# Turning normalised rows by DMA instead of on TensorE, with sums, loads and bias additions moved

## The chip, the cores and the metric

One Trainium2 chip; the program runs on all 8 cores, each with two of the sixteen batches, and the cores share nothing. The metric is the device time of the slowest core, in microseconds (us). Three runs of the kernel before gave a median of 357.73 us (356.91 to 359.35). In the profile's terms PE is TensorE, DVE VectorE, ACT ScalarE, POOL GpSimd and SP SyncE, whose queue issues nearly all DMAs here.

## The reference

For each batch, `x` is 256 x 2048 and `ctx` 256 x 512, all float32:

```python
n = layernorm(x)                        # over the 2048 columns
q, k, v = Wq @ n, Wk @ ctx, Wv @ ctx
a = softmax(q.T @ k / sqrt(256))        # 2048 x 512
x1 = x + Wskip @ n + v @ a.T            # 256 x 2048
y = layernorm(x1)
out = x1 + y @ W.T + bias + (y @ A.T) @ (B * coef)   # W 2048 x 2048, A and B of rank 128
```

## The kernel before

**Precision.** Every large product is made from float16 halves: a float32 operand is scaled by a power of two and written as a high half (ACT, a Copy to float16) and a low half (DVE or POOL, operand minus high half). `three_passes` (L1000 to L1003) then issues three matmuls: high by high, high by low, low by high.

**Attention.** Each batch's 2048 columns are cut into 4 blocks of 512, so there are S = 8 steps. In step s PE runs `skip(s)` (12 matmuls), `energies(s + 1)` (24), and `attention(s)` (24: 12 for the output tile t = 0, 12 for t = 1). DVE takes the maxima of step s + 1 (`negated_max`), inverts its sums, makes the low halves of its four probability tiles (`probability_lo`), normalises the input of step s + 2 (`normalise`), gathers statistics (`added_stats`) and adds the attention output to the resident rows `xb` (`attention_added`). ACT makes exponentials and high halves, POOL the low halves of the normalised input (`normalised_lo`). The probability tiles are turned by DMA transposes on SP's queue, four of 128 x 1024 float16 per step (`probabilities_turned`, L268 to L275).

**Scales.** Keys, values and weights need one maximum over all partitions. DVE reduces it per partition, PE sums or turns it with a tiny matmul (`reductions(s)`, in steps 1, 3 and 4) into a bank of the attention accumulators (`scratch(s)`), and DVE makes the scale. Three waits in `skip` protect that bank: in `skip(2)`, `skip(4)` and `skip(5)` the tile t = 1 waits for `v_scaled`, `diag_ok` and `w_ready`, which DVE signals once it has read the bank.

**Rows for the FFN.** When a batch is complete, `rows_normalise` writes y in row layout, in float32. PE turns it with float32 transposes, four 128 x 128 blocks into one bank per group and 8 groups per batch (`rows_transposed`, L1080). ACT makes the high half of each group from the bank (`rows_hi`, L440), DVE the low half (`rows_lo`, L798). Batch 0 is turned inside steps 5, 6 and 7, batch 1 between the matmuls of `ffn(0, 1)`.

**FFN.** `ffn(q, rt)` multiplies one tile of 128 rows by one quarter q of W: 48 matmuls. There are 4 quarters and 4 row tiles. In between stand `lora_down` (96 matmuls of 256 columns) and `lora_up` (3 matmuls per tile). `ffn(0, 3)` issues its first `lora_up` after 15 matmuls, and that one waits for both low halves of h (`lora_lo`). On DVE's queue these stand behind `weight_lo(1, 0)` and `weight_lo(1, 1)`, which in turn wait until POOL has made the low halves of A and B. POOL's queue there is: 4 bias additions for quarter 0 (`add_bias`, L566, which wait for the bias load), the low halves of A, those of B, and 12 bias additions for the other quarters with no wait ahead of them. SP loads the bias once the first half of batch 1 has been turned (L294, L295), over the buffer `yn[0]`.

The order on every queue is written out by hand; there is no planner.

Of the kernel before, what the change touches and what calls it, by code (L numbers as in the profile page):

```python
# [12 lines left out]
P = 128  # L13
NC = 512
# [12 lines left out]
ALU = mybir.AluOpType  # L27
# [8 lines left out]
def xattn_ffn(nc, x, ctx_, wq, wk, wvT, wskipT, lora_aT, lora_bT, lora_w, wT, bias, out):  # L36
# [8 lines left out]
    WC = 4  # L45
    KC = KT // WC
    GK = NC // P
    GROUPS = CT * KT // GK
    assert B == 2 and CT == 2 and M == NC and STEPS == 4 and Q == 4 and lora_aT.shape[2] == P

    with ExitStack() as stack:
# [46 lines left out]
        yn_early = part(0, 2).bitcast(F32)  # L98
# [106 lines left out]
        yt_done, y_hi, y_lo = sem("yt_done"), sem("y_hi"), sem("y_lo")  # L205
# [10 lines left out]

        PER_TILE = KT // GK
        AT_STEP = {5: (0, 1), 6: (2, 3), 7: (4, 5, 6, 7)}
        GROUP_BANK = [[4, 5, 6, 7, 0, 1, 2, 3], [4, 5, 6, 7, 4, 5, 6, 7]]

        def y_part(b, g, q):
            t, k0 = g // PER_TILE, g % PER_TILE * GK
            return yT[b][:, q, k0:k0 + GK, t * P:(t + 1) * P]

        def group_bank(b, g):
            return bank[GROUP_BANK[b][g]]

# [10 lines left out]
        def _(sp):  # L238
# [75 lines left out]
        def _(act):  # L314
# [123 lines left out]
            def rows_hi(b, g):  # L438
                act.wait_ge(yt_done, GROUPS * b + g + 1)
                act.activation(y_part(b, g, 0), group_bank(b, g)[:, :].rearrange("p (k r) -> p k r", k=GK),  # L440
                               ACT.Copy).then_inc(y_hi, 1)
# [40 lines left out]
            for s in range(S):  # L482

                def rows():
                    for g in AT_STEP.get(s, ()):
                        rows_hi(0, g)
# [19 lines left out]
            for g in range(4):  # L506
                rows_hi(1, g)
            lora_a_scaled()
            for g in range(4, 6):
                rows_hi(1, g)  # L510
            lora_a_hi()
            for g in range(6, GROUPS):
                rows_hi(1, g)
            lora_b_hi()
            for q in range(1, Q):

                act.wait_ge(w_ready, q + 1)
                if q == 1:
                    act.wait_ge(att_done, CT * S)
                else:  # L520
                    act.wait_ge(ffn_done, RT * (q - 1))
                for c in range(WC):
                    weight_hi(q, c)
# [739 lines left out]
```

## Time and profile before

| | |
|---|---|
| median of three runs | 357.73 us |
| the profiled execution: its time | 358.15 us |
| its slowest core's span (core 7) | 356.4 us |
| spans of cores 0 to 7 | 356.0, 352.2, 355.1, 348.5, 345.8, 342.0, 343.5, 356.4 us |
| busy on core 7: PE, DVE, ACT, POOL | 327.7 (92%), 229.1 (64%), 134.0 (38%), 78.4 us (22%) |

The times inside the span are those of the profiled execution, which lies 0.42 us above the median. PE is the busiest engine, but its matmuls are pipelined: one of 512 columns is listed with 379 ns of busy time and the next one starts 0.22 us later. At the lower of the two clock levels they start 0.43 us apart. The eight cores run the same program; they differ by when their first loads arrive and by one stretch at 185 to 208 us.

### The profile page before, as it was taken

What the parts mean: (1) busy time and instruction counts of PE and PEld (TensorE: products, weight loads), DVE (VectorE), ACT (ScalarE), POOL (GpSimd) and SP (SyncE); (2) the same over time, 40 slices, a digit from 0 to 9 for tenths busy, and PEclk for the clock granted to TensorE, in tenths of its full rate; (3) what the DMA queues carried; (4) which work ended last, traced back from release to release, by engine and by line L of the source; (5) the groups of instructions that cost most, each with busy time, mean ns of one, the idle gap of its engine ahead of it and who ended that gap; (6) DMA issues with size and microseconds to landing.
All of it is one profiled execution on the core that took longest, in us unless ns stands there. A gap on an engine that the chain in (4) does not pass through costs nothing.

```text
span 356.4 us, 4029 instructions; the slowest of 8 cores (342.0 to 356.4 us)
## 1 busy us (share of the span) xinstructions
PE 327.7 (92%) x1538; PEld 158.3 (44%) x1538; DVE 229.1 (64%) x378; ACT 134.0 (38%) x188; POOL 78.4 (22%) x73
## 2 busy tenths in 40 slices
PE   5998988897996999799999469999999999999995
PEld 2473433343442445445548224444444444444442
DVE  0298988989879798587959995905639255410101
ACT  1046974868756688702860400007100071000000
POOL 0031320232317442730599700000000000000000
PEclk9699999999998999999999859999999999999999
DMA  7990598524335366591300078000537001000000
GB/s 190 270 335 31 111 258 223 104 43 89 62 71 105 120 118 165 108 371 64 121 0 2 0 247 340 3 0 17 221 118 235 31 0 59 31 0 29 31 29 29
DMA packets 40851, 39.06 MB, mean 110 GB/s; under 512 B 34688, under 2 KB 34944, under 8 KB 38016
## 3 DMA queue, kind: packets, MB, share of 16 engines
q1 hardware_dynamic: 40688, 38.54, 38.2%
q10 hardware_dynamic: 144, 0.26, 0.3%
q8 instruction: 12, 0.20, 0.2%
q14 instruction: 7, 0.06, 0.0%
HBM read 26.21 MB, written 4.19 MB: 85 GB/s over the span
## 4 chain that ended last, share of the span: by engine, by line
PE 61%; DVE 15%; issue 7%; ACT 6%; POOL 6%; DMA 4%; SPq 0%; ACTq 0%; DVEq 0%; POOLq 0%
PE bank L1001 18%; PE bank L1002 18%; PE bank L1003 18%; DVE rowmax L746 3%; PE bank L1010 3%; PE bank L1017 2%; DMA yT_store<-in_wk 2%; ACT prob L378 2%; POOL arena L561 2%; POOL xb L566 1%; DMA yn<-in_bias 1%; DVE stats L689 1%; POOL a_split L572 1%; POOL b_split L572 1%; DVE nmax L756 1%
## 5 line engine op out<-in xcount | busy, mean ns | idle before, releaser
L1001 PE MATMUL bank<-w_split,yT_store 128*128 128x512 f16 x128 | 49.3, 385 | 0.0
L1002 PE MATMUL bank<-w_split,yT_store 128*128 128x512 f16 x128 | 49.3, 385 | 0.0
L1003 PE MATMUL bank<-w_split,yT_store 128*128 128x512 f16 x128 | 49.1, 383 | 0.0
L1002 PE MATMUL bank<-arena,yT_store 128*128 128x512 f16 x128 | 48.5, 379 | 0.0
L1003 PE MATMUL bank<-arena,yT_store 128*128 128x512 f16 x128 | 48.5, 379 | 0.0
L1001 PE MATMUL bank<-arena,yT_store 128*128 128x512 f16 x128 | 48.5, 379 | 0.0
L1001 PE MATMUL bank<-arena 128*128 128x512 f16 x96 | 37.2, 388 | 9.3 <-POOL arena L561 6.8
L648 DVE SCALAR_TENSOR_TENSOR arena<-w_raw,scalars,arena 128x2048 f16<-128x2048 f32 x8 | 33.0, 4141 | 6.8 <-POOL b_split L572 4.8
L1002 PE MATMUL bank<-arena 128*128 128x512 f16 x96 | 37.1, 386 | 0.0
L1003 PE MATMUL bank<-arena 128*128 128x512 f16 x96 | 36.9, 385 | 0.0
L846 DVE SCALAR_TENSOR_TENSOR xb<-bank,scalars,xb 128x512 f32<-128x512 f32 x16 | 12.0, 749 | 31.8 <-PE bank L1003 31.8
L378 ACT ACTIVATE prob<-bank,nmax,scalars 128x512 f32<-128x512 f32 x32 | 24.7, 773 | 17.1 <-DVE nmax L756 17.1
L435 ACT ACTIVATE arena<-w_raw,scalars 128x2048 f16<-128x2048 f32 x8 | 15.5, 1992 | 39.4 <-DVE scalars L810 39.4
L856 DVE SCALAR_TENSOR_TENSOR xb<-bank,scalars,xb 128x512 f32<-128x512 f32 x16 | 11.9, 750 | 27.0 <-PE bank L1003 26.8
L561 POOL TENSOR_TENSOR arena<-xn,arena 128x512 f16<-128x512 f32 x14 | 16.8, 1222 | 49.1 <-ACT arena L372 49.1
L803 DVE TENSOR_REDUCE scalars<-w_raw 128x1 f32<-128x2048 f32 x12 | 27.4, 2282 | 0.2
L746 DVE TENSOR_REDUCE rowmax<-bank 128x1 f32<-128x512 f32 x32 | 21.9, 683 | 2.9 <-PE bank L1003 2.6
L566 POOL TENSOR_TENSOR xb<-xb,yn 128x512 f32<-128x512 f32 x16 | 19.7, 1260 | 18.5 <-DMA yn<-in_bias 18.5
L435 ACT ACTIVATE w_split<-w_raw,scalars 128x2048 f16<-128x2048 f32 x4 | 7.7, 1990 | 41.8 <-DVE scalars L810 41.8
L572 POOL TENSOR_TENSOR w_split<-w_raw,w_split 128x512 f16<-128x512 f32 x16 | 20.0, 1277 | 11.6 <-ACT w_split L432 11.6
L1001 PEld LDWEIGHTS bank<-arena 128*128 128x128 f16 x96 | 9.6, 100 | 23.7 <-POOL arena L561 9.8
L1003 PEld LDWEIGHTS bank<-w_split,yT_store 128*128 128x128 f16 x128 | 12.7, 99 | 15.6 <-issue 0.8
(155 smaller groups left out, 543.2 us busy)
## 6 DMA issues: line engine op xcount, KB each, us to landing
w_raw<-in_wT SPq DMA_DIRECT2D x16, 1024.0 KB, 6.6
out_x<-xb SPq DMA_DIRECT2D x16, 256.0 KB, 2.6
xb<-in_x SPq DMA_DIRECT2D x3, 1024.0 KB, 16.3
yT_store<-in_ctx SPq DMA_DIRECT2D x2, 512.0 KB, 8.1
arena<-in_lora_aT SPq DMA_DIRECT2D x1, 1024.0 KB, 9.2
arena<-in_lora_bT SPq DMA_DIRECT2D x1, 1024.0 KB, 10.3
yn<-in_bias SPq DMA_DIRECT2D x1, 1024.0 KB, 4.9
xb<-in_x SPq DMA_DIRECT2D x1, 512.0 KB, 14.4
```

Source lines behind the costliest of these rows:

```text
L378: act.activation(prob[:, t, :], ebank[t][:, :], ACT.Exp, bias=nmax[:, col(t)], scale=escale[s // STEPS], accum_out=rsum[:, col(t)]).then_i ...
L435: act.activation(w_part_of(q, c, 0), w_chunk(c), ACT.Copy, scale=w_sc[q % 2].scale).then_inc(w_hi, 1)
L561: pool.tensor_tensor(xn[:, s % 2, 1, t, :], xn32[:, t, :], xn[:, s % 2, 0, t, :], ALU.subtract).then_inc(xn_lo, 1)
L566: pool.tensor_tensor(chunk, chunk, bias_sb[:, cols(q)], ALU.add).then_inc(biased, 1)
L572: last = pool.tensor_tensor(lo[:, cols(i)], raw[:, cols(i)], hi[:, cols(i)], ALU.subtract)
L648: return dve.scalar_tensor_tensor(out=lo, in0=raw, scalar=scale, in1=hi, op0=ALU.mult, op1=ALU.subtract)
L746: dve.tensor_reduce(rowmax[:, col(t)], ebank[t][:, :], AX_X, ALU.max).then_inc(max_done, 1)
L803: chain(dve.tensor_reduce(w_part[:, c:c + 1], w_chunk(c), AX_X, ALU.max, apply_absolute_value=True))
L846: dve.scalar_tensor_tensor(out=chunk, in0=lora_bank[rt % 2][:, :], scalar=lora_scale, in1=chunk, op0=ALU.mult, op1=ALU.add).then_inc(lora_ ...
L1001: pe.matmul(dst, lhs[0], rhs[0], start=first, stop=False)
L1002: pe.matmul(dst, lhs[0], rhs[1], start=False, stop=False)
L1003: return pe.matmul(dst, lhs[1], rhs[0], start=False, stop=last)
```

## The change

`rows_transposed` and its matmuls are gone. ACT and DVE now split the normalised rows in row layout: `rows_hi(b, t)` and `rows_lo(b, t)` each write two halves of 1024 columns into a buffer `y_rows(b, t)` in `arena`, and SP turns the buffer with four DMA transposes of 128 x 1024 float16 (`rows_turned`). That is 16 more transposes. On SP's queue those of batch 0 stand behind the probability transposes of steps 5 and 6, those of batch 1 behind the load `load_w(1, 2)` and the end of the last attention. `load_w(1, 3)` and the bias load come after them.

```diff
+            def rows_turned(b, t):
+                turned = yT_store[:, b].rearrange("p (f r) -> p f r", f=2 * KT)
+                blocks = 2 * N // P // 4
+                for i in range(4):
+                    if i % 2 == 0:
+                        sp.wait_ge(y_hi if i == 0 else y_lo, 2 * (CT * b + t + 1))
+                    sp.dma_start_transpose(turned[:, i * blocks:(i + 1) * blocks, t * P:(t + 1) * P],
+                                           y_rows(b, t)[:, i * blocks * P:(i + 1) * blocks * P]).then_inc(y_in[b][t], 16)
+
             for s in range(S):
                 probabilities_turned(s)
+                if s in (5, 6):
+                    rows_turned(0, s - 5)
...
-                if s >= 5:
-                    sp.wait_ge(w_lo, s - 4)
-                    load_w(1, s - 5)
+                if s >= 6:
+                    sp.wait_ge(w_lo, s - 5)
+                    load_w(1, s - 6)
             sp.wait_ge(skip_done, S)
             sp.dma_start(a_raw, lora_aT.rearrange("p k r -> p (k r)")).then_inc(a_in, 16)
             sp.wait_ge(att_done, CT * (S - 1))
             sp.dma_start(b_raw, lora_bT).then_inc(b_in, 16)
+            sp.wait_ge(w_lo, 3)
+            load_w(1, 2)
+            sp.wait_ge(att_done, CT * S)
+            rows_turned(1, 0)
+            rows_turned(1, 1)
             sp.wait_ge(w_lo, WC)
             load_w(1, WC - 1)
 
-            sp.wait_ge(yt_done, GROUPS + PER_TILE)
             sp.dma_start(bias_sb, bias.partition_broadcast(P)).then_inc(bias_in, 16)
```

On ACT `rows_hi(0, t)` stays between the second and third exponential, now in steps 5 and 6 alone; on DVE `rows_lo(0, t)` stays ahead of the first low half of those steps. `rows_normalise(0, 1)` moves from the end of step 4 to the end of step 5. PE waits for `y_in` ahead of the row tiles that it needs.

The bias additions of the quarters 1 to 3 each wait for a finished row tile of the quarter before:

```diff
             for q in range(1, Q):
                 for rt in range(RT):
+
+                    pool.wait_ge(ffn_done, RT * (q - 1) + rt + 1)
                     add_bias(q, rt)
```

On PE the tiny matmuls of `reductions(s)` move from ahead of `attention(s)` to between its two output tiles, and DVE's side moves with them:

```diff
             for s in range(S):
+                if s + 1 < S:
+                    for t in range(NT):
+                        negated_max(s + 1, t)
+                if s + 1 < S:
+                    inverse_sum(s + 1, 0, 1)
+                    if s in (5, 6):
+                        rows_lo(0, s - 5)
+                    probability_lo(s + 1, 0)
+                    inverse_sum(s + 1, 2, 3)
+                    probability_lo(s + 1, 1)
+                if s + 2 < S:
+                    normalise(s + 2)
+                if s:
+                    added_stats(s - 1)
+                if s == 4:
+                    rows_stats(0)
                 if s == 3:
                     dve.wait_ge(w_sum, WC)
                     dve.tensor_reduce(w_rows, w_part, AX_X, ALU.max).then_inc(w_max, 1)
-                if s + 1 < S:
-                    for t in range(NT):
-                        negated_max(s + 1, t)
+                if s == 0:
+                    probability_lo(s + 1, 2)
+                    probability_lo(s + 1, 3)
+                attention_added(s, 0)
+                if 0 < s < S - 1:
+                    probability_lo(s + 1, 2)
                 if s == 1:
                     dve.wait_ge(summed, 1)
                     keys_scale(1, scratch(1)[:, 0:1])
...
                 if s == 4:
                     dve.wait_ge(summed, 3)
                     weight_scale(0, scratch(4)[:, 0:1])
...
+                if 0 < s < S - 1:
                     probability_lo(s + 1, 3)
                 attention_added(s, 1)
 
                 if s == 0:
                     second_maxima()
+                    second_stats(0)
```

In step 0 the third and fourth low half come ahead of `attention_added(0, 0)`, and `second_stats(0)` goes from ahead of it to the end of the step. In the queue behind the last attention DVE runs both `rows_normalise`, `rows_lo(1, 0)`, the maximum of A, `rows_lo(1, 1)`, the maximum of B and then the maxima of W's second quarter.

## Rows read from the trace of the kernel before

**Rows 1.** Span and granted clock by core: one of the eight.

```profile
core 4: 345.8 us, clock 0.985
```

**Rows 2.** PE timeline, core 7: start us, us, engine, line, operation, [idle before <-releaser].

```profile
63.67 0.38 PE L1001 MATMUL bank<-arena,wsk 128*128 128x512 f16 x1
...
67.55 0.39 PE L1001 MATMUL bank<-arena 128*128 128x512 f16 x1 [1.13 <-POOL arena L561]
...
82.57 0.39 PE L1001 MATMUL bank<-arena 128*128 128x512 f16 x1 [1.89 <-POOL arena L561]
...
88.17 0.39 PE L1001 MATMUL bank<-yT_store,arena 128*128 128x512 f16 x1
...
113.16 0.39 PE L1001 MATMUL bank<-arena 128*128 128x512 f16 x1 [3.33 <-POOL arena L561]
...
120.03 1.04 PE L1080 MATMUL bank<-ident,yn 128*128 128x128 f32 x8
120.91 0.38 PE L1001 MATMUL bank<-yT_store,arena 128*128 128x512 f16 x1
...
146.50 0.38 PE L1001 MATMUL bank<-yT_store,arena 128*128 128x512 f16 x1 [1.89 <-DMA yT_store<-yT_store]
...
208.06 0.61 PE L1001 MATMUL bank<-b_split,h_split 128*128 128x512 f16 x1 [7.65 <-DVE h_split L648]
...
212.98 0.38 PE L1001 MATMUL bank<-b_split,h_split 128*128 128x512 f16 x1
```

**Rows 3.** DVE timeline: the two low halves of W, core 7, then core 4.

```profile
187.68 19.00 DVE L648 SCALAR_TENSOR_TENSOR arena<-w_raw,scalars,arena 128x2048 f16<-128x2048 f32 x2 [4.78 <-POOL b_split L572]
186.98 6.56 DVE L648 SCALAR_TENSOR_TENSOR arena<-w_raw,scalars,arena 128x2048 f16<-128x2048 f32 x2 [4.53 <-POOL b_split L572]
```

**Rows 4.** POOL timeline, core 7: bias additions of quarter 0, then those of the rest.

```profile
173.70 4.97 POOL L566 TENSOR_TENSOR xb<-xb,yn 128x512 f32<-128x512 f32 x4 [18.48 <-DMA yn<-in_bias]
...
187.56 14.71 POOL L566 TENSOR_TENSOR xb<-xb,yn 128x512 f32<-128x512 f32 x12
```

**Rows 5.** DVE timeline, core 7: one low half from SBUF, then steps 1 and 3.

```profile
27.85 0.69 DVE L719 TENSOR_TENSOR arena<-xn,arena 128x512 f16<-128x512 f32 x1
...
59.31 0.15 DVE L624 TENSOR_SCALAR scalars<-bank 128x1 f32<-128x1 f32 x1
...
60.59 0.14 DVE L645 TENSOR_SCALAR scalars<-scalars 128x1 f32<-128x1 f32 x1
...
66.64 2.07 DVE L648 SCALAR_TENSOR_TENSOR w_split<-prob,rinv,w_split 128x512 f16<-128x512 f32 x2
...
89.39 0.14 DVE L761 RECIPROCAL rinv<-rsum 128x2 f32<-128x2 f32 x1
...
93.52 1.28 DVE L781 BATCH_NORM_STATS2 stats<-xb 128x6 f32<-128x512 f32 x2
```

**Rows 6.** Windows: PE, PEld, DVE, ACT, POOL busy; PEclk, DMA, GB/s; core 7, then 6.

```profile
114.00:118.00 4.00, 4.00 (x13) 1.45 (x11) 3.44 (x5) 0.78 (x2) 4.00 (x3) 0.60 0.16 30
111.00:115.00 4.00, 4.00 (x21) 1.78 (x19) 3.93 (x7) 0.72 (x2) 4.00 (x3) 1.00 0.18 34
```

**Rows 7.** SP timeline, core 7: last two transposes of step 7, one load.

```profile
141.83 2.55 SPq L274 DMA_TRANSPOSE yT_store<-yT_store  x2
148.18 0.33 SPq L262 DMA_DIRECT2D w_raw<-in_wT  x1
```

**Rows 8.** DMA issues, core 7: line, queue, kind, count, KB each, us to landing.

```profile
arena<-in_lora_bT SPq DMA_DIRECT2D x1, 1024.0 KB, 10.3
yn<-in_bias SPq DMA_DIRECT2D x1, 1024.0 KB, 4.9
...
yT_store<-yT_store SPq DMA_TRANSPOSE x2, 3.2
```

**Rows 9.** ACT timeline, core 7: a high half of 1024 columns from SBUF.

```profile
96.08 1.06 ACT L365 ACTIVATE arena<-yT_store 128x1024 f16<-128x1024 f32 x1
```

**Rows 10.** DVE timeline, core 7: the first normalised tile of batch 1.

```profile
155.32 1.35 DVE L793 TENSOR_SCALAR yn<-xb,mv,rstd 128x2048 f32<-128x2048 f32 x1 [0.82 <-POOL rstd L544]
```

More of the change, by code:

```diff
@@ L97, in xattn_ffn @@
         yn = [sb("yn", [P, N], F32)[:, :], prob[:, :, :].rearrange("p t m -> p (t m)")]
-        yn_early = part(0, 2).bitcast(F32)
+        HALF = N // 2
         k0_raw = prob[:, 0:CT, :]
@@ L204, in xattn_ffn @@
         yn_done, biased = sem("yn_done"), sem("biased")
-        yt_done, y_hi, y_lo = sem("yt_done"), sem("y_hi"), sem("y_lo")
+        y_hi, y_lo = sem("y_hi"), sem("y_lo")
+        y_in = [[sem(f"y_in{b}{t}") for t in range(CT)] for b in range(B)]
         h_done, h_hi, h_lo = sem("h_done"), sem("h_hi"), sem("h_lo")
@@ L214, in xattn_ffn, with y_rows @@
         X0_LOADS = ((0, 0, 4), (1, 0, 2), (1, 2, 3), (1, 3, 4))
[L217 to L226, printed above, removed]
+        def y_rows(b, t):
+            return part(2, 2) if b and t else part(0, 2)
         def w_chunk(c):
@@ L436, in weight_hi, with rows_hi @@
                                scale=w_sc[q % 2].scale).then_inc(w_hi, 1)
[L438 to L441, printed above, removed]
+            def rows_hi(b, t):
+                if b or t:
+                    last = (0, 0) if t and not b else (0, 1)
+                    act.wait_ge(y_in[last[0]][last[1]], 64)
+                act.wait_ge(yn_done, CT * b + t + 1)
+                for i in range(2):
+                    half = slice(i * HALF, (i + 1) * HALF)
+                    act.activation(y_rows(b, t)[:, half], yn[b * t][:, half], ACT.Copy).then_inc(y_hi, 1)
             def lora_hi(b):
@@ L484, in rows @@
                 def rows():
-                    for g in AT_STEP.get(s, ()):
-                        rows_hi(0, g)
+                    if s in (5, 6):
+                        rows_hi(0, s - 5)
                 if s + 1 < S:
@@ L504, in _ @@
                     weight_scaled(s - 4)
-            for g in range(4):
-                rows_hi(1, g)
+            rows_hi(1, 0)
+            act.wait_ge(att_done, CT * S)
+            rows_hi(1, 1)
             lora_a_scaled()
-            for g in range(4, 6):
-                rows_hi(1, g)
             lora_a_hi()
-            for g in range(6, GROUPS):
-                rows_hi(1, g)
             lora_b_hi()
@@ L794, in rows_normalise, with rows_lo @@
                                   ALU.subtract, ALU.mult).then_inc(yn_done, 1)
-            def rows_lo(b, g):
-                dve.wait_ge(y_hi, GROUPS * b + g + 1)
-                dve.tensor_tensor(y_part(b, g, 1), group_bank(b, g)[:, :].rearrange("p (k r) -> p k r", k=GK),
-                                  y_part(b, g, 0), ALU.subtract).then_inc(y_lo, 1)
+            def rows_lo(b, t):
+                for i in range(2):
+                    dve.wait_ge(y_hi, 2 * (CT * b + t) + i + 1)
+                    half = slice(i * HALF, (i + 1) * HALF)
+                    dve.tensor_tensor(y_rows(b, t)[:, N + i * HALF:N + (i + 1) * HALF], yn[b * t][:, half],
+                                      y_rows(b, t)[:, half], ALU.subtract).then_inc(y_lo, 1)
             def weight_max(q, c):
@@ L941, in _ @@
                     skip_lo(1)
[L942 to L944 removed]
+                if s in (4, 5):
+                    rows_normalise(0, s - 4, yn[0])
             added_stats(S - 1)
```

87 lines of the change are left out of this document (19 added, 68 removed).

## The prediction

> **What bounds it now.** I read the span and clock of the cores first, then the PE timeline of the slowest core, then the other engines at its gaps. The cores differ: core 4 takes 345.8 us [rows 1], core 7, the slowest, 356.4. The profiled execution's own time is 358.15 us; my sum is made against it. It lies 0.4 above the median, which is less than I can resolve.
>
> On PE [rows 2] work is nearly gapless but for two kinds of wait. In the steps the input of the next energies is late (1.13, 1.89 and 3.33 us at 67.55, 82.57 and 113.16): a chain from PE's energies over DVE's maxima and low halves, its normalisation, ACT and POOL. So in the steps DVE's order sets the end. The other is 7.65 us at 208.06: the first `lora_up` waits for the low halves of h. DVE is in two low halves of W for 19.00 us there, while core 4 needs 6.56 for the same two [rows 3]. On core 7 the twelve bias additions run undisturbed, 14.71 us [rows 4], and DVE starts after them: 14.7 + 2 x 2.3 is about 19. The kernel's time is that of a core on which this fell badly.
>
> The Trainium skill ("SBUF — State Buffer", "SBUF: two separate sides") says that the port shared by DVE and GpSimd is a lock, held for the whole instruction by whichever starts first. By that rule each half of W would wait for one addition at most, 2 x (2.15 + 1.23) = 6.8 us for the pair, and a change of the additions could save nothing. Core 4 agrees with it, core 7 doesn't; since core 7 sets the time, I go by its row.
>
> **Bias additions.** Each now waits for a finished row tile. Three tiles are finished when B's low half ends, so three additions (3 x 1.23 = 3.7 us) still meet the two halves of W instead of twelve. At worst the pair then ends 3.7 + 4.3 = 8.0 us after its start instead of 19.0; at best it takes core 4's 6.56 [rows 3]. The wait of 7.65 goes. So does the lower clock behind it: the twelve matmuls from 208.06 take 4.92 us against 12 x 0.216 = 2.6, which is 2.3 us. I leave 0.5 for what remains. Sum: **-9.4**. The other nine run beside later FFN matmuls, where DVE waits for PE anyhow; what is late next is A's low half (below).
>
> **Transposes on PE.** Eight take 0.88 us from 120.03 to 120.91 [rows 2], so a group of four 0.44. Batch 1's eight groups stood between FFN matmuls: **-3.5**. Batch 0's, another 3.5, stood in steps 5 to 7; there the DVE chain or a DMA ends the wait, so I count them inside the next terms, as shift of the start of each attention.
>
> **Sums, step 1.** DVE's scale chain (59.31 to 60.7 [rows 5]) moves behind normalisation, statistics, `attention_added(1, 0)` and the first of the two low halves. It would begin near 67.9 and signal `v_scaled` near 69.3. But `skip(2)`, tile 1, waits for that signal. `skip(2)` starts at 63.67 [rows 2], so its second tile is ready at 65.2 and waits 4.0 us. Energies(3) then start at 70.6 instead of 67.55. What a wait of this length does to the clock: after the 3.33 wait at 113.16, 24 matmuls take 6.87 us until 120.03 against 5.2, 1.7 lost, granted clock 0.60 [rows 2, 6]. Core 6 with the same wait kept 1.00 [rows 6]. With it energies(3) are 4.75 late. The wait of 1.89 ahead of energies(4) gives most of it back: **+2.9** there (+1.3 without the fall, as DVE also stands idle some 1.1 us in step 0, waiting for the fourth high half while `second_stats(0)` is no longer there to fill it).
>
> **Sums, step 3.** The reduction that gives `w_max` moves from the head of the step to behind `added_stats(2)`. PE now wants it in the middle of attention(3). In the trace DVE comes from the reciprocal at 89.39 to the end of those statistics at 94.8, 5.4 us [rows 5]. Ahead lie the last maximum and its negation (0.9), behind it the reduction itself (0.15): 6.5 us after the end of energies(4). PE has only 12 matmuls to do in it, 2.6 us (energies(4) end just ahead of 88.17 [rows 2]). It waits 3.9, and the clock costs 1.7. Less 0.3 of gaps that vanish: **+5.3**. The bounds: 3.6 if the clock holds, 5.6 if no gap vanishes.
>
> **Sums, step 4.** Weight scale out of the chain, 0.6. `skip(5)` tile 1 now waits for `w_ready`, which splits the wait of 3.33 in two, of which I expect the fall of the clock half as often (0.8 of 1.7): **-1.4**, bounds 0 and -2.3.
>
> **Rows of batch 0.** Row-layout halves are not seen in the trace. A high half of 1024 columns from SBUF takes 1.06 [rows 9], two per tile. A low half of 512 takes 0.69 [rows 5]; 1024 costs between that and 1.38, I take 1.2, as the fixed part is paid once. So steps 5 and 6 get 2.4 us of it on DVE where two groups cost 1.3, and step 5 gets `rows_normalise(0, 1)` at its end (1.4), ahead of the maxima of step 7. In the trace's frame the last low half of step 7 is ready near 143.7 instead of 142.4.
>
> What decides is SP. A transpose holds its queue 1.28 us and lands 3.2 after its issue begins [rows 7, 8]. In step 5 the four extra ones fit. In step 6 those of tile 1 can start only when the high half is made (136.9) and the low half (138.3), so they keep SP until 142.0. A load of 1 MB is next (0.33), then the four of step 7: the last begins at 146.2 and lands at 149.4 at the earliest. As the DMA engines also have that load and eight transposes in a row, I take 151, the far bound 153. Attention(7), which starts at 146.50 [rows 2], is **+4.5** (3 to 6.5). PE waits 9 us, longer than at 208.06, so I take the same clock loss: **+2.2**.
>
> The Trainium skill ("Advanced Engine Details and Errata", "X-Bar Transpose (TRN2)") states that transpose DMAs are as fast as regular ones. In this trace they aren't on the issuing queue, 1.28 us against 0.33 [rows 7]; by the rule the sum would be that of the first rival below.
>
> **Rows of batch 1, loads.** After the last attention (5.3 us from 146.50 on) DVE normalises as before, 3.5 us later, 1.35 per tile [rows 2, 10]; the high halves (2.1 per tile) are done 7 and 9 us after it, and SP turns eight tiles in 10 us. Only then come the load of W and the bias, issued 17 us after the end of attention(7). The bias alone lands after 4.9, a second megabyte behind another after 10.3 [rows 8]; I take 8.5. Quarter 0's additions take 4.97 [rows 4] and A's low half 4.5: it is there 35.5 us after attention(7), when PE, three FFN tiles (31.6) later, waits for it. **+3.7** (bounds 0 and 6), and half a chance or more of a lower clock after it: **+1.2**. FFN tiles 2 and 3 get their rows in time (14 and 20 us after attention(7)).
>
> **Sum.** -9.4 - 3.5 + 2.9 + 5.3 - 1.4 + 4.5 + 2.2 + 3.7 + 1.2 = +5.5. 358.15 + 5.5 is about **363.6 us**, slower by 1.6%.
>
> **Rivals.**
> *The transposes cost what loads cost* (ends faster). If each held SP 0.33 us and moved like a load, step 7's would land near 146.9 and the bias 8 us earlier: attention(7) +0.4 with a clock loss of 1.7, no wait for A. That takes 4.1, 0.5 and 4.9 off: 354.1. It decides from about 0.5 us per transpose. Against it: both of [rows 7] are of the very shape. 0.09.
> *The clock holds in the waits, or they are shorter.* Core 6 speaks for it. Without the losses of 1.6, 1.7, 2.2 and 1.2: 356.9; with one or two of them, up to 360. No change that shows. 0.22.
> *The DMA engines back up.* Loads and transposes stand behind one another in steps 6, 7 and after the last attention; both ends of my bounds high (+2, +2.3) give 368. 0.12.
> *The additions don't make room* (the change doesn't do what it says). If the three left still win every turn and the DVE halves are late by all of 3.7 beyond what I counted, 367. 0.03.
>
> **Numbers.** Forecast 0.54, about nine tenths of it over 361.3. A measurement of this kernel can tell 1% from no change. Slower 0.49 + 0.12 + 0.03 = 0.64, same 0.05 + 0.22 = 0.27, faster 0.09. The range leaves out the first rival and the top of the third: 356.5 to 368.5; the forecast's own is 360 to 367.
>
> **What would show it.** In the changed profile: PE idle about 4 us inside `skip(2)`, released by DVE's scale; about 4 us between the tiles of attention(3), ahead of the turned maxima; 7 to 9 us ahead of attention(7), released by a DMA; no float32 transposes; no wait near the first `lora_up`, but 2 to 5 us ahead of `lora_down`, released by POOL; the pair of W's halves near 8 us on DVE, and cores closer to each other than 14 us. If the first three waits are missing, I am wrong on the order of DVE and SP; if they are there and the time isn't, on the clock.

## The result, and the profile after

The changed kernel takes 368.77 us (median of 4 runs), the kernel before, run beside it, 357.32. The ratio is 1.03, with a 95% interval of 1.0205 to 1.0395: slower, by 11.4 us where 5.5 was forecast. The forecast was 363.6; the result lies 0.3 us above the top of the stated range (356.5 to 368.5). The profiled execution took 369.08 us, its slowest core 367.2. From the profile page of the changed kernel, the span in 40 slices (granted clock in tenths, busy tenths of the DMA engines):

```profile
span 367.2 us, 3892 instructions; the slowest of 8 cores (359.6 to 367.2 us)
...
PEclk9999999899699999759999699999999999999999
DMA  7980995232604196898891046500535301000000
```

The granted clock dips in slices 8, 11, 17 and 18, and 23 (9.18 us each), every time in or behind a wait of PE. PE timeline of core 1, the slowest (start us, us, engine, line, operation, [idle before <-what ended it]). The rows are the first matmul behind each wait of over 1 us from `skip(2)` on, but for two of 2.06 and 1.03, and two places where the clock is back:

```profile
67.03 0.61 PE L1010 MATMUL bank<-arena,wsk 128*128 128x512 f16 x1 [5.22 <-DVE scalars L654]
...
94.80 0.58 PE L1036 MATMUL bank<-ident,scalars 128*1 128x128 f32 x2 [3.93 <-DVE scalars L924]
...
100.77 0.38 PE L1011 MATMUL bank<-arena,wsk 128*128 128x512 f16 x1
...
159.75 0.58 PE L1010 MATMUL bank<-yT_store,arena 128*128 128x512 f16 x1 [10.93 <-DMA yT_store<-yT_store]
...
165.61 0.38 PE L1012 MATMUL bank<-yT_store,arena 128*128 128x512 f16 x1
...
195.77 0.38 PE L1033 MATMUL bank<-scalars,ones 128*128 128x1 f32 x2 [1.16 <-DVE scalars L816]
...
205.28 0.37 PE L1010 MATMUL bank<-yT_store,a_split 128*128 128x256 f16 x1 [4.57 <-POOL a_split L579]
```

The wait at the first `lora_up` [rows 2] is gone. In its place PE waits inside `skip(2)` for the scale of V, between the tiles of attention(3) for the maximum of W, 10.93 us ahead of attention(7) for the last turned probabilities, and ahead of `lora_down` for the low half of A. A matmul of 512 columns that has 0.58 to 0.61 in its row here stands where the granted clock is 0.50 (1.2 GHz), one of 0.38 where it is 1.00 (2.4 GHz).

The other engines of the same core. DVE: the two low halves of W, which meet three additions.

```profile
209.66 7.99 DVE L657 SCALAR_TENSOR_TENSOR arena<-w_raw,scalars,arena 128x2048 f16<-128x2048 f32 x2 [10.00 <-POOL b_split L579]
```

SP's queue in steps 6 and 7 and behind attention(7), and what of it lands when (a row of the DMA issues, its last number the us from issue to landing):

```profile
142.22 5.27 SPq L274 DMA_TRANSPOSE yT_store<-arena  x4
147.54 0.56 SPq L253 DMA_DIRECT2D w_raw<-in_wT  x1
148.20 2.72 SPq L265 DMA_TRANSPOSE yT_store<-h_split  x1
150.96 3.87 SPq L265 DMA_TRANSPOSE yT_store<-split_slot  x1
154.88 2.64 SPq L265 DMA_TRANSPOSE yT_store<-yT_store  x2
...
174.86 11.75 SPq L274 DMA_TRANSPOSE yT_store<-arena  x8
...
187.26 0.44 SPq L301 DMA_DIRECT2D yn<-in_bias  x1
```

```profile
yn<-in_bias SPq DMA_DIRECT2D x1, 1024.0 KB, 8.3
```

POOL: quarter 0's additions, A's low half, and the three additions that DVE's pair meets.

```profile
195.74 4.94 POOL L573 TENSOR_TENSOR xb<-xb,yn 128x512 f32<-128x512 f32 x4 [24.44 <-DMA yn<-in_bias]
200.64 4.49 POOL L579 TENSOR_TENSOR a_split<-arena,a_split 128x512 f16<-128x512 f32 x4
...
209.53 3.72 POOL L573 TENSOR_TENSOR xb<-xb,yn 128x512 f32<-128x512 f32 x3
```

To see where the time went, I cut every trace at the same matmuls of PE: the first one of attention(1), (3), (5) and (7), of ffn(0,0) and of ffn(1,0). The stretches are medians over the eight cores of the profiled execution, in us; the kernels other than the first two are those of the experiments below:

| kernel | time | att(1) to (3) | (3) to (5) | (5) to (7) | att(7) | ffn(0,0) to ffn(1,0) |
|---|---|---|---|---|---|---|
| before | 357.32 | 30.1 | 32.7 | 25.6 | 5.2 | 58.3 on four cores, 68 on four |
| after | 368.77 | 33.3 | 35.2 | 33.3 | 7.1 | 62.2 |
| waits of additions alone | 349.16 | 30.4 | 32.7 | 25.6 | 5.2 | 58.3 |
| + all sums moved | 352.99 | 30.4 | 36.1 | 25.7 | 5.2 | 58.3 |
| + step 4's sum alone | 346.13 | 30.6 | 31.5 | 25.6 | 5.2 | 58.3 |
| + step 4, rows of batch 1 | 343.19 | 29.9 | 30.4 | 25.6 | 5.2 | 54.8 |
| the same, step 0's order too | 345.05 | 32.0 | 30.4 | 25.6 | 5.2 | 54.8 |
| after, additions free | 379.06 | 34.1 | 35.3 | 32.9 | 7.0 | 62.3, one core 73.6 |
| after, sums back (cores 4, 5) | 371.70 | 32.4 | 31.8 | 33.8 | 7.3 | 62.9 |
| after, rows and loads behind | 368.22 | 34.1 | 35.2 | 27.6 | 7.8 | 65.9 |
| after, bias early | 367.53 | 34.3 | 35.3 | 33.0 | 7.0 | 59.5 |
| after, filled wait | 368.56 | 32.3 | 35.3 | 32.9 | 5.2 | 63.6 |
| after, three parts back | 363.27 | 32.3 | 31.8 | 27.6 | 6.8 | 66.0 |
| + load of W ahead | 358.88 | 32.2 | 32.4 | 27.6 | 6.9 | 62.9 |

The times are medians of all runs, but in some executions of every kernel one die or both run slower at a lower granted clock; without these the kernel with the sums back has 365.1 (two runs of six; of its profiled execution only cores 4 and 5 were undisturbed) and the one with three parts back 361.7 (six of ten). From ffn(1,0) on nothing differs. The sum over the two slowest cores (before core 7, after core 1) closes: after, attention(1) comes 3.5 us earlier, then +3.4, +4.8, +8.6, +2.8 and -5.3 give +10.8, as the spans do (356.4 and 367.2). The early start is luck and not the change: the first matmul of `skip(0)`, ahead of everything that the change moves, comes at 31.1 us on core 1 after and at 34.3 on core 7 before. With equal starts the spans would differ by some 14 us (an estimate from these two figures).

### The profile page after: what moved, and what is told of

Read it like the earlier page. It is cut to its first block, busy times and chain, and to the rows that moved or that the text cites. A ratio compares the mean times of both kernels' runs of the same rounds, so it can differ in the third digit from the quotient of the medians.

```text
span 367.2 us, 3892 instructions; the slowest of 8 cores (359.6 to 367.2 us)
## 1 busy us (share of the span) xinstructions
PE 325.2 (89%) x1474; PEld 151.6 (41%) x1474; DVE 218.9 (60%) x370; ACT 133.8 (36%) x180; POOL 77.2 (21%) x73
## 4 chain that ended last, share of the span: by engine, by line
PE 62%; DVE 15%; SPq 7%; DMA 5%; ACT 4%; issue 3%; POOL 3%; ACTq 0%; DVEq 0%; POOLq 0%
PE bank L1010 19%; PE bank L1012 19%; PE bank L1011 19%; SPq L274 4%; DVE rowmax L755 2%; DMA yn<-in_bias 2%; SPq L265 2%; PE bank L1019 2%; PE bank L1026 2%; DMA yT_store<-in_wq 2%; DVE stats L790 2%; ACT prob L384 1%; POOL xb L573 1%; DVE xb L783 1%; DVE w_split L657 1%
## 5 line engine op out<-in xcount | busy, mean ns | idle before, releaser
L1012 PE MATMUL bank<-w_split,yT_store 128*128 128x512 f16 x128 | 48.5, 379 | 0.0
L1011 PE MATMUL bank<-w_split,yT_store 128*128 128x512 f16 x128 | 48.5, 379 | 0.0
L1010 PE MATMUL bank<-w_split,yT_store 128*128 128x512 f16 x128 | 48.5, 379 | 0.0
L657 DVE SCALAR_TENSOR_TENSOR arena<-w_raw,scalars,arena 128x2048 f16<-128x2048 f32 x8 | 22.8, 2855 | 13.5 <-POOL b_split L579 10.0
L857 DVE SCALAR_TENSOR_TENSOR xb<-bank,scalars,xb 128x512 f32<-128x512 f32 x16 | 12.0, 748 | 29.1 <-PE bank L1012 29.1
L867 DVE SCALAR_TENSOR_TENSOR xb<-bank,scalars,xb 128x512 f32<-128x512 f32 x16 | 12.0, 750 | 28.8 <-PE bank L1012 26.9
L1010 PE MATMUL bank<-yT_store,arena 128*128 128x512 f16 x32 | 14.3, 448 | 12.4 <-DMA yT_store<-yT_store 10.9
L783 DVE SCALAR_TENSOR_TENSOR xb<-bank,scalars,xb 128x512 f32<-128x512 f32 x16 | 11.8, 740 | 19.6 <-PE bank L1012 19.6
L579 POOL TENSOR_TENSOR w_split<-w_raw,w_split 128x512 f16<-128x512 f32 x16 | 18.2, 1174 | 13.3 <-ACT w_split L438 13.3
L1010 PE MATMUL bank<-arena,wsk 128*128 128x512 f16 x32 | 13.0, 407 | 7.3 <-DVE scalars L654 5.2
```

The costliest lines, as they stand in the source:

```text
L579: last = pool.tensor_tensor(lo[:, cols(i)], raw[:, cols(i)], hi[:, cols(i)], ALU.subtract)
L657: return dve.scalar_tensor_tensor(out=lo, in0=raw, scalar=scale, in1=hi, op0=ALU.mult, op1=ALU.subtract)
L783: dve.scalar_tensor_tensor(out=chunk, in0=abank[s % 2][t][:, :], scalar=oscale[b], in1=chunk, op0=ALU.mult, op1=ALU.add).then_inc(x1_done, 1)
L1010: pe.matmul(dst, lhs[0], rhs[0], start=first, stop=False)
L1011: pe.matmul(dst, lhs[0], rhs[1], start=False, stop=False)
L1012: return pe.matmul(dst, lhs[1], rhs[0], start=False, stop=last)
```

## The experiments

**The waits of the additions, taken from the change and added to before.** Two kernels, one edit in either direction (code is abridged here and below):

```
# free additions: the changed kernel without
-                    pool.wait_ge(ffn_done, RT * (q - 1) + rt + 1)
                     add_bias(q, rt)
# waits alone: the kernel before, and in its loop
+                    pool.wait_ge(ffn_done, RT * (q - 1) + rt + 1)
```

> The changed kernel without the waits of the twelve later bias additions. If the twelve additions on GpSimd hold off VectorE as on four cores of the kernel before, the two low halves of W take 19 us on some cores, the first lora_up waits 7 to 8 us, and the slowest core is at 376 to 378 us. Rival: in the new order the additions have no effect on the end, since A's low half is late anyway. Then 369.

> The kernel before with one part of the change alone: each later bias addition waits for a finished row tile. By the sum of the prediction the 7.65 us ahead of the first lora_up and the 2.3 us of lower clock go, less 0.5: 348 to 349 us, ratio 0.975, and the cores differ by less than 8 us instead of 14. Rival: three additions are enough to hold the low halves up, or the additions later hold up others. Then 353 to 357.

Measured: 379.06 us (ratio 1.0566, 1.05 to 1.0632) without the waits in the changed kernel, 349.16 (0.9723, 0.9612 to 0.9834) with them in the kernel before. Both as expected, within 1 us. POOL, then DVE, of the free kernel's slowest core:

```profile
208.20 14.73 POOL L573 TENSOR_TENSOR xb<-xb,yn 128x512 f32<-128x512 f32 x12
```

```profile
208.33 16.75 DVE L655 SCALAR_TENSOR_TENSOR arena<-w_raw,scalars,arena 128x2048 f16<-128x2048 f32 x1 [10.01 <-POOL b_split L579]
```

The same of the kernel with waits alone (core 1, its slowest), then the first DVE and the second POOL instruction of the two rows by themselves:

```profile
188.33 7.81 POOL L566 TENSOR_TENSOR xb<-xb,yn 128x512 f32<-128x512 f32 x3
```

```profile
188.45 6.56 DVE L650 SCALAR_TENSOR_TENSOR arena<-w_raw,scalars,arena 128x2048 f16<-128x2048 f32 x2 [4.39 <-POOL b_split L572]
```

```profile
188.45 3.28 DVE L650 SCALAR_TENSOR_TENSOR arena<-w_raw,scalars,arena 128x2048 f16<-128x2048 f32 x1 [4.39 <-POOL b_split L572]
189.55 3.31 POOL L566 TENSOR_TENSOR xb<-xb,yn 128x512 f32<-128x512 f32 x1
```

There are two outcomes. In one, DVE stands back for every addition: without the waits one low half of W lasts 16.75 us, the twelve additions and then its own 2. In the other the two engines take turns, one instruction each: here each low half lasts 3.3 us, one addition (1.25) and its own 2, and the additions behind it last 3.3 as well, one low half and their own 1.25. The pair then ends after 6.56. In the kernel before both outcomes stand side by side; on core 4, whose pair took 6.56 [rows 3], POOL's twelve took 22.95, four of them 3.31 each and the others 1.27:

```profile
186.85 22.95 POOL L566 TENSOR_TENSOR xb<-xb,yn 128x512 f32<-128x512 f32 x12
```

POOL starts first by 0.12 to 0.18 us on every core of these kernels, whichever outcome follows. Before, DVE stood back for all twelve on four cores of eight; in the free kernel it did on one core of eight, and its span is 376.8 where the rest have 361.2 to 368.4. The waits do not choose the outcome, they make the bad one short: with three additions in reach DVE stands back for all three on four cores of the kernel with waits alone and on three of the changed kernel, and the pair takes 7.99 there in place of 19.0. The kernel's time is that of the unlucky core, so the median over cores would have missed this.

**Sums back, and sums alone.** The changed kernel with the reductions on DVE and PE where they were, and the kernel with waits alone with them moved:

```
 for s in range(S):                      # DVE, sums alone
-    if s == 3: dve.wait_ge(w_sum, WC); ... .then_inc(w_max, 1)
...
-    if s == 1: ... keys_scale, values_scale      # s == 3: diagonal, s == 4: weight_scale
...
+    if s == 3: ... .then_inc(w_max, 1)           # behind added_stats(s - 1)
     attention_added(s, 0)
     probability_lo(s + 1, 2)
+    if s == 1: ...                               # s == 3, s == 4 likewise
     probability_lo(s + 1, 3)
# PE: reductions(s) between the tiles of attention(s)
```

> The changed kernel with the sums where they were before: w_max at the head of step 3, the three scales ahead of the inverse sums, the tiny matmuls ahead of attention(s). Rows by DMA and the waits of the additions stay. If the waits inside skip(2) and attention(3) and the lower clock behind them cost what the trace of the changed kernel shows (energies(6) end 8.8 us later than before, counted from energies(2)), this gives 360 us, 8 to 9 less than the 368.8 of the changed kernel, and no wait over 2 us inside skip(2) or attention(3). Rival: the delay in the steps is swallowed by the wait of attention(7) for its transposes, because SP's queue is what sets the end there. Then 365 to 368.

> The kernel of 349.16 us (before, with the additions behind finished tiles) with one more part of the change: the sums placed as the change places them; rows stay on PE. Sums theory (the middle of the steps costs what the prediction's three terms for it say, +2.9, +5.3 and -1.4): 349.2 + 6.8 = 356, with PE waits of 4 to 6 us in skip(2) on the slowest core and 3.9 in attention(3). Absorption theory (waits in the steps replace waits that other engines ended anyhow, since the same kernel with the sums taken back from the change gained only about half of 6.8 at its best): 351 to 352. If over 358, the clock makes the waits dearer than their length.

Measured: sums back 371.70 (1.018, but 0.9959 to 1.0402; its lowest run is 363.51), which decides nothing by its time; its stretches say 3.4 for attention(3) to (5) and 0.9 ahead of it, half of the 8.8 that was expected, and nothing of it is swallowed ahead of attention(7) (33.8 against 33.3). Sums alone 352.99 (0.985, 0.9802 to 0.9898): 3.8 above the kernel with waits, not the 6.8 of the sum. That is 3 below the first theory and 1 above the second; step 3 went by the first, step 1 in part by the second. PE of its slowest core:

```profile
67.45 0.39 PE L1004 MATMUL bank<-arena,wsk 128*128 128x512 f16 x1 [2.96 <-DVE scalars L647]
...
93.79 0.58 PE L1030 MATMUL bank<-ident,scalars 128*1 128x128 f32 x2 [3.93 <-DVE scalars L920]
```

Attention(3) to (5) is 3.4 longer. The wait inside `skip(2)` costs nothing by its length: with the sums in their old place PE waits one place later, ahead of energies(3), for POOL, and att(1) to (3) is 30.4 in both. The cores differ, though. Counted from the first matmul of `skip(0)`, attention(3) starts after 53.8 us on every core of the kernel with waits alone; with the sums moved it starts after 53.4 or 53.5 on the four cores that keep the full clock behind the wait, and after 54.9 to 56.2 on the four that lose it (waits of 3.26 to 4.22 us). The slowest core of the kernel with waits alone:

```profile
68.66 0.39 PE L1003 MATMUL bank<-arena 128*128 128x512 f16 x1 [2.44 <-POOL arena L561]
```

**Step 4's sum alone.**

```
 attention_added(s, 0)
 probability_lo(s + 1, 2)
+if s == 4: dve.wait_ge(summed, 3); weight_scale(0, scratch(4)[:, 0:1])
 probability_lo(s + 1, 3)
# PE: reductions(4) between the tiles of attention(4)
```

> The kernel of 349.16 us with only step 4's sum placed as in the change (weight scale behind the third low half). The term of the prediction for it alone is -1.4 (bounds 0 and -2.3): 347.8, with the wait of 3.33 ahead of energies(6) shorter by 0.6 and a new one of 2 us in skip(5). Rival: W of quarter 0 is scaled later too and its chunks' low halves come later on DVE, which gives it back: 349 to 351.

Measured: 346.13 (0.9639, 0.9589 to 0.9688), 3.0 less, though the two intervals overlap. In the table the stretch it touches is shorter by 1.2; the rest lies in stretches that the edit doesn't reach. The wait of 3.33 [rows 2] is now one of 2.06 inside `skip(5)`, at the full clock, and the term of -1.4 is right by the stretch.

```profile
110.30 0.39 PE L1004 MATMUL bank<-arena,wsk 128*128 128x512 f16 x1 [2.06 <-DVE scalars L812]
```

**Rows and loads behind step 7's probabilities.** SP's queue alone:

```
-if s in (5, 6): rows_turned(0, s - 5)
+if s == 5: rows_turned(0, 0)
+if s == 7: rows_turned(0, 1)
-if s >= 6: sp.wait_ge(w_lo, s - 5); load_w(1, s - 6)
+if s == 7:
+    for c in range(2): sp.wait_ge(w_lo, c + 1); load_w(1, c)
```

> The changed kernel, but on SP's queue the four transposes of rows (0, 1) and the load of W's first chunk stand behind the probability transposes of step 7 instead of ahead of them. If SP's queue is what delays attention(7), the wait of 10 to 11 us ahead of it falls to 2 to 3 us, the lower clock behind it goes, and the time is 358 us. Rival: what delays it is DVE and ACT, which split the rows ahead of the low halves of step 7. Then the wait stays at 7 us or more, and the time is 364 or above.

Measured: 368.22 (1.0261, 1.0186 to 1.0336). A miss of 10 us. (5) to (7) falls from 33.3 to 27.6, as SP's queue was what held most of it up, but the wait ahead of attention(7) is still 4.80, not 2 to 3, and the lower clock stays behind it. PE of its slowest core, core 2:

```profile
155.96 0.59 PE L1013 MATMUL bank<-yT_store,arena 128*128 128x512 f16 x1 [4.80 <-DMA yT_store<-yT_store]
196.42 0.59 PE L1036 MATMUL bank<-scalars,ones 128*128 128x1 f32 x2 [4.51 <-DVE scalars L819]
205.94 0.27 PE L1013 MATMUL bank<-yT_store,a_split 128*128 128x256 f16 x1 [1.64 <-POOL a_split L582]
```

Behind attention(7), the maxima of `lora_bT` (a wait of 0.94) and of W's second quarter wait for loads that now start later, and eight transposes of batch 1 that stand behind those loads take 16.81 us on the queue instead of 11.75. Nearly all of the gain is paid back there (the FFN's stretch is 65.9 against 62.2) and in the steps ahead. The same core's queue ahead of attention(7), with no load in front of the probabilities:

```profile
147.39 1.23 SPq L265 DMA_TRANSPOSE yT_store<-h_split  x1
148.67 1.33 SPq L265 DMA_TRANSPOSE yT_store<-split_slot  x1
150.83 2.62 SPq L265 DMA_TRANSPOSE yT_store<-yT_store  x2
```

The four now take 5.2 us of the queue, where the changed kernel takes 9.2. The rival has the rest: DVE ends the last low half of step 7 23.4 us after the first matmul of attention(5) in this kernel and in the changed one, and 21.6 after it in the kernel before.

**Three parts back at once, then one load more.** The first has the sums back, rows and loads behind, and the bias load ahead of the last four transposes; the second also has the last chunk of W ahead of the eight:

```
 load_w(1, 2)
+sp.wait_ge(w_lo, WC)
+load_w(1, WC - 1)
 sp.wait_ge(att_done, CT * S)
 rows_turned(1, 0)
 sp.dma_start(bias_sb, ...)
 rows_turned(1, 1)
-sp.wait_ge(w_lo, WC)
-load_w(1, WC - 1)
```

> The changed kernel with three parts taken back or moved: sums where they were, the four row transposes of tile 1 and two loads of W behind step 7's probability transposes, the bias load ahead of the last four row transposes. Additivity (the prediction's terms each go: 6.8, 6.7 and 4.9 from 368.8): 350.5, near the 349.2 of the kernel with waits alone. Row theory (every term of the change's queue work comes back as a later wait on a load or a DVE maximum, as it did with the queue alone moved, 368.2): only the sums' part is gained, 361 to 364, with new waits of PE on w_max in ffn(0,2) and for lora inputs.

> The kernel of 363.27 us (sums back, tile 1's rows behind step 7, bias ahead) with one load more moved: the last chunk of W's second quarter ahead of the eight row transposes of batch 1, where it stood behind them. Queue theory (PE's wait of 6.0 us on the maximum in ffn(0,2) is that load, issued 1 us after its neighbours' eight transposes end): the wait goes, with 1.3 of lower clock: 356 to 357. Rival (the load then stands in front of the transposes and the bias): the wait moves to the rows of tile 2 or to lora_down, 360 to 363.

Measured: 363.27 (1.009, 1.0041 to 1.0139) and 358.88 (1.0034, 0.9995 to 1.0073). The row theory holds for the first. For the second the rival holds by its waits, while the time lies between the two forecasts. The terms of this queue didn't add. In the first PE waits 6.02 us for the last chunk's maximum, in the second that wait is gone and these stand there:

```profile
172.73 0.38 PE L1036 MATMUL bank<-scalars,ones 128*128 128x2 f32 x2 [2.54 <-DVE scalars L632]
179.36 0.39 PE L1013 MATMUL bank<-w_split,yT_store 128*128 128x512 f16 x1 [1.70 <-DMA yT_store<-arena]
194.75 0.37 PE L1013 MATMUL bank<-yT_store,a_split 128*128 128x256 f16 x1 [4.71 <-POOL a_split L582]
```

**The bias load alone**, moved from behind the last load to ahead of the last four transposes:

> The changed kernel with only the bias load moved, from behind all loads to ahead of the last four row transposes. By the prediction's own chain (transposes, load, bias, additions, A's low half) the bias comes 6 us or more earlier and PE's 4.6 us ahead of lora_down go, with the 2.3 us of half clock in its 96 matmuls: 362 to 364. Rival (the load of W behind it is late instead): the wait of 1.2 on the maximum in ffn(0,2) grows to 3 or more, 366 to 368.

Measured: 367.53 (1.0277, 1.0214 to 1.0339). The stretch of the FFN is 59.5 against 62.2: the 4.57 and the half clock behind it go, and the wait for the maximum grows from 1.16 to 2.71. That is the first theory's stretch and the rival's wait; the time, which came out at the rival's, has 1 us in it from the steps ahead of attention(3), which the edit doesn't reach.

**Is it the wait that lowers the clock?** 38 matmuls put ahead of attention(7), waiting for nothing but the exponentials:

```
+if s == S - 1:
+    pe.wait_ge(exp_done, NT * S)
+    for _ in range(38): pe.matmul(bank[0][:, :], wsk[:, 0, 0, 0:P], wsk[:, 0, 0, :], start=True, stop=True)
 attention(s)
```

> The changed kernel with 38 matmuls of 512 columns (8.2 us at the full clock), whose results nothing reads, put ahead of attention(7), in the wait for the turned probabilities. Clock theory (the half clock during attention(7) comes of the wait): attention(7)'s matmuls take 5.2 us in place of 8.0, so 368.8 - 2.8 = 366. Rival (the clock falls whether or not PE is busy there, or the fall only moves to the next wait): no change, 368 to 370. If the filling matmuls end later than the transfer, PE shows no wait ahead of attention(7) and the time says less.

Measured: 368.56 (1.0282, 1.023 to 1.0335). The 24 matmuls of attention(7) take 5.2 us on seven cores, as in the median of the kernel before, and 8.2 on core 7, the slowest. The first matmul on core 0, then on core 7:

```profile
158.41 0.38 PE L1010 MATMUL bank<-yT_store,arena 128*128 128x512 f16 x1 [2.13 <-DMA yT_store<-yT_store]
...
157.59 0.59 PE L1010 MATMUL bank<-yT_store,arena 128*128 128x512 f16 x1 [3.20 <-DMA yT_store<-yT_store]
```

and the same 5 us of either (PE, PEld, DVE, ACT, POOL busy; PEclk; DMA; GB/s):

```profile
158.00:163.00 5.00, 4.59 (x22) 2.12 (x23) 0.75 (x1) 0.00 (x0) 0.49 (x1) 1.00 0.88 242
158.00:163.00 5.00, 5.00 (x13) 1.73 (x12) 0.10 (x1) 0.00 (x0) 0.00 (x0) 0.50 0.94 270
```

Attention(7) keeps the full clock on the seven cores where 1.46 to 2.13 us of the wait are left, and the time doesn't move: ffn(0,0) to ffn(1,0) takes 63.6 in place of 62.2, since `lora_down` waits for the same bias (5.26 us on core 7, in place of 4.57). The clock theory holds for the mechanism; its 366 took no account of the next wait.

**Rows of batch 1 alone, on the kernel with waits and step 4's sum.** Batch 0's rows stay on PE; batch 1's are split in row layout and turned behind the last load of W's second quarter, the bias load ahead of the first low halves' transposes:

```
+sp.wait_ge(att_done, CT * S)
+rows_turned(0)     # hi, hi, bias, lo, lo of tile 0 of batch 1
+rows_turned(1)
-ffn(0, 1, rows_and_sum)     # PE: eight transposes between the matmuls
+ffn(0, 1, lora_sum)         # and y_in instead of y_lo ahead of ffn(0, 2), lora_down
```

> The kernel of 346.13 us (before, additions behind finished tiles, step 4's sum moved) with the rows of batch 1 alone split in row layout and turned by DMA, behind the last load of W's second quarter; the bias load goes ahead of the four transposes of the first low halves. Batch 0's rows stay on PE. Step theory (the change loses by what it puts into the steps and ahead of loads; batch 1's rows by themselves give what the prediction's term says, 3.5): 342.6, with 54.8 us between the first matmul of ffn(0,0) and that of ffn(1,0) in place of 58.3. Rival (eight more transposes on the queue and the DMA engines delay the bias and so A's low half even here, or the half clock follows): a wait of PE ahead of lora_down, 345 to 349.

Measured: 343.19 (0.9584, 0.9512 to 0.9657), the stretch 54.8 us, both as expected. The stretch is shorter by 3.5 us; the time, by 2.9, is within what the intervals of the two kernels can tell apart. On its slowest core no wait over 0.9 us is left behind the start of attention(7). It beats both kernels. Its queue:

```profile
146.71 0.33 SPq L267 DMA_DIRECT2D w_raw<-in_wT  x1
147.09 0.43 SPq L304 DMA_DIRECT2D arena<-in_lora_aT  x1
147.56 0.43 SPq L306 DMA_DIRECT2D arena<-in_lora_bT  x1
152.49 0.33 SPq L267 DMA_DIRECT2D w_raw<-in_wT  x1
157.33 4.42 SPq L290 DMA_TRANSPOSE yT_store<-arena  x2
161.79 0.56 SPq L289 DMA_DIRECT2D yn<-in_bias  x1
162.40 12.14 SPq L290 DMA_TRANSPOSE yT_store<-arena  x6
```

All four loads are out before the first row transpose, and three of them before the end of attention(7) at 150.4.

**Step 0's order.** On that kernel, DVE's `second_stats(0)` at the end of step 0 and two low halves ahead of `attention_added(0, 0)`, as in the change:

> The kernel of 343.19 us (before with waits of the additions, step 4's sum moved, batch 1's rows in row layout) with step 0 of DVE in the change's order: low halves 2 and 3 of step 1 ahead of attention_added(0, 0), second_stats(0) at the end of the step. Step-0 theory (the stretch from attention(1) to attention(3) was still 1.8 to 2.1 us longer with the sums taken back from the change, 31.9 to 32.3 against 30.1 to 30.4 in the medians of the cores, and only step 0's order and rows are left to explain it): that stretch 1.8 us longer, 345.0. Rival (that stretch absorbs it, or its length goes with the time at which a core starts): 343, no change.

Measured: 345.05 (0.9659, 0.9611 to 0.9707), and att(1) to (3) 32.0 in place of 29.9. The intervals of the two times overlap, so the stretch has to decide, and the rival said that its length goes with the time at which a core starts. It doesn't: counted from the first matmul of `skip(0)`, attention(3) starts after 53.8 or 53.9 us on every core of the kernel before this edit, and after 56.0 (six cores), 56.5 and 56.8 with it.

## Why the prediction was right or wrong

The direction was right and the waits stand where they were foreseen, but the size was half of what came: 5.5 us forecast, 11.4 between the medians, 10.8 in the sum over the slowest cores. Two terms were sized wrong, attention(7) and A's low half, and a third was right in size for a wrong reason, step 1. Some 3 us more were hidden by the early start of core 1, which is luck.

**Bias additions (-9.4).** Right. The interval on the losing cores falls by 10.1 (68.4 to 58.3), the kernel by 8.2, as the winning cores then set its time. The pair took 7.99 on three cores and 6.56 on five, the "at worst 8.0" and "at best" 6.56 of the prediction.

**Transposes of batch 1 (-3.5).** Right: the stretch goes from 58.3 to 54.8 when they are taken by themselves.

**Step 1's sum (+2.9).** Wrong in its reason. The wait was foreseen where it stands, for DVE's scale, but not that it takes the place of one for POOL ahead of energies(3): by the sums alone the stretch is 30.4 as before, and only the four cores that lost the clock paid for it. The stretch did grow by 3.2 in the changed kernel (3.6 counted from `skip(0)`), of which step 0's order makes 2.1 (by the last experiment). The prediction had that order only as 1.1 us of idle DVE inside this term. That the term came out near its size is luck. The rest, 1.1 to 1.5, was not separated.

**Step 3's and 4's sums (+5.3, -1.4).** Right in kind and place (3.9 forecast, 3.93 measured, and the half clock behind it). By the stretches they come to +3.4 on the kernel with waits, against 3.9; -1.2 of it is step 4's. On the slowest core of the changed kernel it is +4.8.

**Attention(7) (+4.5).** This step failed, by its size: (5) to (7) grew by 7.7 in the median and 8.6 on the slowest core. The prediction took 1.28 us a transpose [rows 7] and had the last one begin 4 us after the load's issue. Core 1 reaches attention(5) 4.7 us later than core 7 did before, so the load was due at 142.0 + 4.7 = 146.7 and starts at 147.54, 0.8 late. But the four transposes behind it take 9.2 us of the queue instead of 5.1: 2.72, 3.87 and 2.64 for two. Without the load in front they take 5.2, as the kernel with rows and loads behind shows, and (5) to (7) is 5.7 shorter there. The other 2.0 goes with DVE, whose last low half is 1.9 later, where the prediction had 1.3. Windows of the changed kernel's core 1, the first with row transposes in flight, the others with the load and the probabilities:

```profile
144.00:148.00 4.00, 4.00 (x20) 1.75 (x19) 3.97 (x10) 3.71 (x6) 0.00 (x0) 1.00 1.04 194
148.00:152.00 4.00, 0.82 (x4) 0.19 (x2) 2.89 (x5) 3.97 (x3) 1.51 (x2) 0.99 0.53 107
152.00:156.00 4.00, 0.00 (x0) 0.00 (x0) 0.00 (x0) 2.21 (x2) 4.00 (x4) 0.50 1.09 303
```

The engines are full at 194 GB/s while they transpose (the first window), and at 401 while they load:

```profile
156.00:160.00 4.00, 4.00 (x20) 1.86 (x19) 4.00 (x3) 0.00 (x0) 0.00 (x0) 1.00 0.99 401
```

(the kernel before, core 7). So a transposed byte costs the DMA engines twice a loaded one. In the changed kernel the load and the transposes do not overlap either. In steps of 1 us the same core's DMA engines move nothing from 149 to 150, though the load was issued at 147.54 and a transpose at 148.20; then they move up to 393 GB/s (153 to 154), the packets of the load, and only from 154.1 on those of the probabilities, whose last starts at 158.9. So the probabilities wait for the whole load and for the 1.6 us ahead of it in which nothing moves (148.8 to 150.4). The prediction's "far bound 153" was this case, but too small: attention(7) starts at 159.75, which is 155 in the frame of the trace before. The Trainium skill ("Advanced Engine Details and Errata", "X-Bar Transpose (TRN2)") expects 350 to 400 GB/s of a transpose; its "DMA: Bandwidth & Descriptors", "Latency and other measured facts", has 261 where the middle dimension isn't contiguous, as it isn't in these destinations (two tiles share each block of `yT`). The trace, at 194, lies below both, and nearer to the second.

**Its clock (+2.2).** 2.8 on the slowest core. Right in kind. That the wait brings it is borne out by the filled kernel on seven cores of eight.

**A's low half (+3.7) and clock (+1.2).** 4.57 and 2.3 (the 96 matmuls of `lora_down` take 12.9 us at the lower clock for 10.6), and a wait of 1.16 for W's maximum that wasn't in the sum: 3.1 more than forecast. The chain was right, link by link: the bias is issued 19.3 us after attention(7) instead of 17, lands after 8.3 (8.5 forecast), additions 4.94, low half 4.49.

The sum of the misses on the slowest core, stretch by stretch: -3.0 up to attention(3) (the early start, which hid the growth of 3.4), +0.9, +4.1, +0.6 and +2.7, together 5.3.

The rivals: that the additions make no room is refuted by the two kernels above, that transposes cost what loads cost by the windows, that the clock holds by the changed kernel's trace, where it falls behind the wait in attention(3) and behind that of attention(7) on all eight cores. "The DMA engines back up" (368) is the rival that came nearest, and it too was sized low for attention(7): 2 us over the forecast, where 4.1 came.

What stays open: what decides which of the two outcomes a core gets in the additions; why the clock falls behind a wait on some cores and holds on others (the last section); and why the DMA engines of core 1 stand idle between the rows and the load. Turning the rows on a second queue was not tried.

## What to carry over

A queue's terms can't be priced one at a time: moving four transposes and two loads out of the way gave 5.7 us there, and the kernel was 0.5 faster, since later loads and maxima were late instead, and only the version that left batch 0's rows on PE and issued every load but the bias ahead of the first row transpose kept its gain (3.5 us forecast and measured in its stretch). Price a DMA transpose by twice its bytes on the DMA engines and by its time on the queue: 256 KB at 194 GB/s are 1.35 us, and each holds the queue for 1.3. The two run side by side and count once (eight held the queue 11.75 us), but the whole of a load that is issued in front comes on top. And where two engines hold each other up, read the pair on every core: the kernel's time is that of the core on which it fell badly.

## What the runs showed of the hardware

- DVE and POOL, started within 0.2 us of each other on operands in SBUF, POOL first: either they take turns, one instruction each (two low halves in 6.56, additions of 3.31 between them), or DVE stands back until POOL's queue of additions is empty (one low half of 2 us lasted 16.75 beside twelve additions of 14.73). The Trainium skill ("SBUF — State Buffer", "Who interferes with whom") has issue order decide who blocks, for the length of an instruction. The first outcome agrees with it; in the second DVE stood back for all twelve instructions, and the measurement decides.
- DMA engines, one core: 194 GB/s at a busy share of 1.04 while they transpose, 401 at 0.99 while they load, and nothing at all for 1 us between the two (149 to 150 in the changed kernel).
- The length of a wait alone doesn't say whether the granted clock falls behind it. In the kernel with step 0's order, the 48 matmuls of energies(3) and attention(2) behind the first of these rows (core 6) took 10.5 us, those behind the second (core 3) 12.2. In the kernel before, attention(7) on core 6 waited 2.05 us and the granted clock was 0.50 from 144 to 146; on core 0 of the filled kernel it waited 2.13 and kept 1.00.

```profile
65.34 0.39 PE L1033 MATMUL bank<-arena 128*128 128x512 f16 x1 [3.51 <-POOL arena L581]
...
67.81 0.39 PE L1033 MATMUL bank<-arena 128*128 128x512 f16 x1 [3.16 <-POOL arena L581]
```
